# Second attention's projections as three fp32r terms, and matmuls without a use left out, in a two-layer decoder

## The chip, the cores and the metric

One Trainium2 chip, all 8 cores. Two cores share a batch element; there is no traffic between cores. The metric is the device time of the slowest core, in microseconds.

## The reference

A decoder with two layers, post-norm, D = 256, 512 tokens in each of 4 batch elements, a context of 64 tokens:

```python
x = _layernorm(x + _L0_attn_ref(x, ...))      # 16 heads, causal
x = _layernorm(x + _L0_xattn_ref(x, ctx, ctx, mask, ...))
x = _layernorm(x + _L0_ffn_ref(x, ...))       # shared + 8 experts, top 2, sqrt(softplus)
x = _layernorm(x + _L1_attn_ref(x, W, b))
x = _layernorm(x + _L1_xattn_ref(x, ctx, ctx, ...))  # window of 64 keys, rope
x = _layernorm(x + _L1_ffn_ref(x, ...))       # swiglu, shared + 8 experts, top 2

def _L1_attn_ref(x, W, b):                    # "the second attention"
    q, k, v = jnp.split(jnp.einsum('bsd,fd->bsf', x, W) + b, 3, axis=-1)
    attn = jax.nn.softmax(jnp.einsum('bik,bjk->bij', q, k) / k.shape[-1], axis=1)
    return jnp.einsum('bij,bjk->bik', attn, v)
```

The second attention has one head of 256 and its softmax runs over the queries.

## The kernel before

Each core computes the first layer for all 512 tokens of its batch element, in two halves of 256 tokens (h = 0, 1), since the second attention needs keys, values and queries of all. From the second attention's output on it keeps its own half only. One program per engine, synchronised by semaphores. The stages, by the profiled core's time: first attention (0 to about 110 us); the rest of the first layer for both halves (to 201); projections of the second attention (201.6 to 213.8); its scores, softmax and weighting (to 226.2); a cross attention in which 64 of the core's tokens take part and the norms around it (to 247.9); the second feed-forward, 36 chunks (to the end).

From the last quarter of the first attention to the projections the halves' programs are Python generators (`half(h)` on each engine), cut at each `yield`. `interleave` (L102) starts both and then advances one of them for each digit of the engine's string in `ORDER` (L89): "0" half 0, "1" half 1. What an engine does in which order there is thus a table written out by hand. Behind it each engine's program is straight code.

Feature-major data lives in `XT[h]` (two blocks of 128 features by 256 tokens, fp32). The norm's result X is turned by TensorE (`turn`, L523) into PSUM banks `m_[2]` and `m_[3]`; ScalarE copies block 0 to `XT` (`turned`, L914) and VectorE block 1 (`turned`, L1333). The projections `d_q` and `d_k` are four blocks of `feature_major` (L347), `d_v` two of `token_major` (L352), each two fp32 matmuls of 256 columns. The profile records every fp32 matmul as two instructions. ScalarE makes `qT` (L978), VectorE `kT` (L1501) and, with the bias, the values `v_d` (L1505).

Other stages already compute in three terms: an operand is split into a part in fp32r (`...h`) and the remainder (`...l`), and the products high x high, low x high and high x low are added up in PSUM. `tokh[h]` and `tokl[h]` hold the split tokens of the first feed-forward (`XTh`/`XTl` for half 0, the later `hmh`/`hml` for half 1), `f0h`/`f0l` its weights, which lie in the buffers `w13h`/`w13l` and `w2h`/`w2l` of the second one. ScalarE splits those weights in the first attention, one expert behind each group of exponentials from group 3 on (L999), GpSimd makes the remainders (L1159).

`keep_warm(n)` (L723 to L726) issues n bf16 matmuls of 512 columns into a spare PSUM bank; nobody reads them. It is called with 3 behind the second attention's scores, 16 behind its weighting, and with 6, 12, 2 and 14 in the cross attention: ahead of the scores (L771), behind them, ahead of the turn of the attended tokens (L796), and behind the output projection (L800). The first attention has fillers of its own (L444, L473), which stay.

The path of the cross attention: transposes L757, ScalarE copy L1023, projections L763, VectorE rope L1587 and L1592, scores L771, VectorE L1599 and L1601, ScalarE exponential L1026, transposes L776, ScalarE L1028, weighting L782, VectorE L1607 and L1609, transposes L796, ScalarE L1038, output projection L800, VectorE L1627 and the norm (L1569, L1571; GpSimd L1137, L1139; VectorE L1206), transposes L789, ScalarE and VectorE L1033 and L1615, first chunk L814.

Of the kernel before, what the change touches and what calls it, by code (L numbers as in the profile page):

```python
# [26 lines left out]
P = 128  # L27
# [45 lines left out]
def offsets(cols):  # L73
    at, out = 0, {}
    for name, n in cols.items():
# [21 lines left out]
    "dve": (  # L97
          "0010000010000101100000000111101010110100101000001000100010100110110100111110011101011011101110110001"
          "111"),
}  # L100


def interleave(engine, half):
# [4 lines left out]
    for h in ORDER[engine]:  # L108
# [13 lines left out]
                 "xt2_v": 1, "g_ls": 1, "g_a": 1, "g_b1": 1, "g_c": 1, "g_cmb": 1, "e_ct": 1,  # L122
                 "ln2_ag": 1, "ln2_done": 1, "xt3_v": 1, "d_k": 2, "d_va": 1},
    "dve_masked": {"x_sm": 2 * HN, "e_u": NE + 1},
# [4 lines left out]
HALF_DMAS = "x_in xt_in".split()  # L129
SEMS = """f0_hi f0_lo w_c w_c2 w_bc w_aq w_akv w_rows w_rows2 w_o w_b w_d ctx_in pen_in f0_in pen cast setup a_pad a_one a_bias dve_own0 dve_own1 dve_owna  # L130
a_tq a_tkv a_qr a_kr a_q2 a_kt a_k2 a_vt a_v a_s a_mx a_nt a_qm a_st a_ex a_keep a_pv a_ot a_sa a_sp a_sat
# [8 lines left out]
def decoder(nc, x, ctx_in, mask, weights, rows, cols, consts, b2rows, xt, f0, experts, out):  # L140
    with ExitStack() as ctx:
# [31 lines left out]
        f0h, f0l = first_layer(w13h, w2h), first_layer(w13l, w2l)  # L173
        tokh, tokl = (XTh, hmh), (XTl, hml)

        def both(name, shape, dt=F32):
# [74 lines left out]
        def at(h, name, n=1):  # L251

            return group[h][name], base[name] + n

        def w(name):
            a, b = WO[name]
            return W[:, a:b].rearrange("p (k n) -> p k n", k=KC)
# [29 lines left out]
        with nc.Block() as block:  # L287
# [54 lines left out]
            def _(pe):  # L342
                mm, tr = nc.tensor.matmul, nc.tensor.transpose

                def feature_major(dst, wt, m0, rhs):
                    for k in range(KC):
                        last = mm(dst, wt[:, k, m0:m0 + P], rhs[:, k, :], start=(k == 0), stop=(k == KC - 1))  # L347
                    return last
# [168 lines left out]
                def half(h):  # L517
# [152 lines left out]
                    pe.wait_ge(s["w_d"], 16)  # L670
                    for n, name in enumerate(("d_q", "d_k")):
                        for blk in range(KC):
                            if n or blk:
                                yield
                            feature_major(m_[n][:, blk * HALF:(blk + 1) * HALF], w(name), blk * P, XT[h])\
                                .then_inc(g["d_qk"], 1)
                    yield
                    for t in range(HN):
                        last = token_major(m_[2][:, t * D:(t + 1) * D], XT[h], t, w("d_v"))
                    last.then_inc(g["d_v"], 1)  # L680
# [41 lines left out]

                def keep_warm(n, spare=bank[3]):  # L723

                    for _ in range(n):
                        mm(spare[:, :], identb[:], causalb[:].unsqueeze(1).to_broadcast([P, 4, P]), start=True, stop=True)  # L726


                for j in range(NT):
# [10 lines left out]
                    last.then_inc(s["d_s"], 1)  # L740
                keep_warm(3, bank[5])
                for j in range(NT):
# [3 lines left out]
                    for t in range(HN):  # L746
                        last = mm(bank[4 + 2 * t][:, 0:D], ex[h][:, tk, t * P:(t + 1) * P], v_d[h][:, tk, :],
                                  start=(j == 0), stop=(j == NT - 1), skip_group_check=True)
                        if j == NT - 1:
                            last.then_inc(s["d_out"], 1)  # L750
                keep_warm(16)

# [14 lines left out]
                mm(bank[7][:, :], identb[:], windowb[:].unsqueeze(1).to_broadcast([P, 8, SK]), start=True, stop=False)  # L767
                keep_warm(6)
                pe.wait_ge(s["w_qt"], 2)
                for k in range(KC):  # L770
                    last = mm(bank[7][:, :], qw[:, k, :], kb[1][:, k, :, :], start=False, stop=(k == KC - 1))  # L771
                last.then_inc(s["w_s"], 1)
                keep_warm(12)
                pe.wait_ge(s["w_ex"], 1)
# [17 lines left out]
                turn_tokens(1, 1)  # L792
                keep_warm(2)
                pe.wait_ge(s["w_on"], 1)
# [6 lines left out]
                last.then_inc(s["w_out"], 1)  # L801
                keep_warm(14)

# [77 lines left out]
            def _(act):  # L881
# [27 lines left out]
                def half(h):  # L909
# [63 lines left out]
                    yield  # L973
                    turned(XT[h], "xt3_ps", "xt3_a")
                    for blk in range(KC):
# [15 lines left out]
                for n in range(GROUPS - NJ):  # L991
                    for i in range(HPT):
                        exponent(HPT * n + i)
                        if i == 2 and n % NJ == 2 and n > NJ:
                            turned_sums(n // NJ - 1)
                    if n >= FIRST_AT:
                        if n == FIRST_AT:
                            act.wait_ge(s["f0_in"], 32)
                        A(f0h[n - FIRST_AT], fbuf[:, n - FIRST_AT, 0:D], ACT.Copy).then_inc(s["f0_hi"], 1)  # L999
                interleave("act", half)  # L1000


# [62 lines left out]
            def _(pool):  # L1065
# [88 lines left out]
                for n in range(GROUPS - NJ):  # L1154
                    keep(n)
                    if n >= FIRST_AT:
                        e = n - FIRST_AT
                        pool.wait_ge(s["f0_hi"], e + 1)
                        pool.tensor_tensor(f0l[e], fbuf[:, e, 0:D], f0h[e].bitcast(F32), ALU.subtract).then_inc(s["f0_lo"], 1)  # L1159
                pool.wait_ge(s["w_c2"], 16)  # L1160
                interleave("pool", half)
# [31 lines left out]
            def _(v):  # L1193
# [133 lines left out]
                def half(h):  # L1327
# [168 lines left out]
                    yield  # L1496
                    turned(XT[h], "xt3_ps", "xt3_v")
                    for blk in range(KC):
# [314 lines left out]
```

## Time and profile before

| | us |
|---|---|
| median of 3 runs (lowest, highest) | 339.24 (336.43, 351.65) |
| the profiled execution's own time | 338.2 |
| its span on the slowest core, core 5 | 336.6 |
| spans of the other cores | 326.7 to 335.6 |
| TensorE matmul busy, core 5 | 297.9 (88%) |
| TensorE weight load / VectorE / ScalarE / GpSimd busy | 216.4 / 197.3 / 132.9 / 133.7 |
| share of the chain of waits: TensorE / VectorE / ScalarE / GpSimd | 69% / 12% / 4% / 2% |

The span runs from the first to the last instruction of a core; the execution's own time also holds what lies around it. "PEclk" is the clock that TensorE was granted, 1.00 being 2.4 GHz; it is read by stretch. The chain of waits is followed back from the last instruction, at each step to what released it. Busy shares alone say little here, because the stages have different limits and a filler counts as busy.

### The profile page before, as it was taken

The numbers are of one execution on the slowest core, as the hardware profiler recorded it, in microseconds if no ns is written. First come the engines' busy times: TensorE is split into PE (matmuls) and PEld (weight loads), VectorE is DVE, ScalarE is ACT, GpSimd is POOL, SyncE is SP. The second block draws the span as 40 slices with busy tenths as digits, with TensorE's granted clock in tenths as the row PEclk, the third lists the DMA queues.
The fourth block names the chain that finished last, engine by engine and source line by source line (L and its number), as shares of the span: only waits on it lengthen the run. The fifth ranks groups of instructions, "written<-read, shape, count | busy, mean of one in ns | idle before, by whom it ended". The sixth has DMA issues, their size and how long they took to land.

```text
span 336.6 us, 6681 instructions; the slowest of 8 cores (326.7 to 336.6 us)
## 1 busy us (share of the span) xinstructions
PE 297.9 (88%) x1880; PEld 216.4 (64%) x1880; DVE 197.3 (59%) x504; ACT 132.9 (39%) x326; POOL 133.7 (40%) x166
## 2 busy tenths in 40 slices
PE   2799999999999866999698988899898989999992
PEld 1354432434343745988587867775478979999991
DVE  2445513555651558675687874254338986766765
ACT  1011133445443024343657321320227657776760
POOL 3432201234343130004433011404028889999971
PEclk9969658999999978567999999999999999999998
DMA  6999100000000000000000024400005646656300
GB/s 147 312 283 319 43 0 0 3 3 2 0 1 2 1 2 0 0 2 1 0 2 2 2 64 155 142 0 3 0 0 155 187 137 187 187 186 188 97 18 31
DMA packets 13987, 24.10 MB, mean 72 GB/s; under 512 B 2104, under 2 KB 8320, under 8 KB 13568
## 3 DMA queue, kind: packets, MB, share of 16 engines
q1 hardware_dynamic: 13952, 23.68, 23.5%
q8 instruction: 17, 0.28, 0.3%
q14 instruction: 18, 0.15, 0.2%
HBM read 23.41 MB, written 0.26 MB: 70 GB/s over the span
## 4 chain that ended last, share of the span: by engine, by line
PE 69%; DVE 12%; issue 8%; ACT 4%; DMA 2%; POOL 2%; SPq 1%; DVEq 0%; POOLq 0%; ACTq 0%
PE psum L475 7%; PE psum L826 6%; PE psum L429 6%; PE psum L828 6%; PE psum L827 6%; PE psum L484 3%; PE psum L726 3%; PE psum L347 3%; PE psum L352 3%; PE psum L646 3%; PE psum L408 2%; PE psum L444 2%; PE psum L437 2%; PE psum L585 2%; PE psum L738 2%
## 5 line engine op out<-in xcount | busy, mean ns | idle before, releaser
L1164 POOL TENSOR_TENSOR w13l<-fbuf,w13h 128x512 fp32r<-128x512 f32 x36 | 47.6, 1325 | 17.6 <-ACT w13h L1007 16.4
L1303 DVE TENSOR_REDUCE nm<-psum 128x1 f32<-128x128 f32 (+3 forms) x64 | 28.4, 486 | 32.5 <-PE psum L437 32.5
L826 PE MATMUL psum<-XTh,w13h 128*128 128x256 f32 x140 | 39.7, 284 | 0.0
L827 PE MATMUL psum<-XTh,w13l 128*128 128x256 f32 x140 | 39.6, 283 | 0.0
L828 PE MATMUL psum<-XTl,w13h 128*128 128x256 f32 x140 | 39.6, 283 | 0.0
L429 PE MATMUL psum<-r_a 32*128 32x128 f32 (+3 forms) x128 | 37.5, 533 | 1.0 <-DVE nm L1303 0.5
L475 PE MATMUL psum<-r_a 32*128 32x512 f32 (+3 forms) x128 | 32.5, 520 | 0.7 <-ACT r_d L891 0.7
L1179 POOL TENSOR_TENSOR w2l<-fbuf,w2h 128x256 fp32r<-128x256 f32 x35 | 27.2, 781 | 0.6 <-ACT w2h L1013 0.6
L1686 DVE SCALAR_TENSOR_TENSOR r_c<-r_c,psum 128x256 f32<-128x256 f32 x36 | 15.2, 421 | 20.3 <-ACT r_c L1048 19.7
L827 PEld LDWEIGHTS psum<-XTh,w13l 128*128 128x128 f32 x140 | 26.9, 192 | 0.0
L828 PEld LDWEIGHTS psum<-XTl,w13h 128*128 128x128 f32 x140 | 26.9, 192 | 0.0
L826 PEld LDWEIGHTS psum<-XTh,w13h 128*128 128x128 f32 x140 | 26.9, 192 | 0.0
L1679 DVE TENSOR_TENSOR hml<-r_c,hmh 128x256 fp32r<-128x256 f32 x35 | 24.6, 702 | 0.4 <-ACT hmh L1055 0.3
L1048 ACT ACTIVATE r_c<-psum 128x256 f32<-128x256 f32 x36 | 13.8, 384 | 24.0 <-PE psum L828 20.5
L646 PE MATMUL psum<-fbuf,r_b 128*128 128x256 f32 x72 | 18.8, 388 | 4.6 <-DVE r_b L1476 4.6
L901 ACT ACTIVATE r_b<-psum 128x512 f32<-128x512 f32 (+1 forms) x32 | 14.8, 491 | 20.3 <-PE psum L475 19.9
L826 PE MATMUL psum<-w2h,hmh 128*128 128x256 f32 x70 | 20.1, 287 | 2.8 <-POOL w2l L1179 2.6
L1007 ACT ACTIVATE w13h<-fbuf 128x512 fp32r<-128x512 f32 x36 | 22.2, 622 | 0.0
L1082 POOL TENSOR_SCALAR_AFFINE_SELECT r_b<-r_b 128x256 f32<-128x256 f32 x16 | 6.5, 407 | 33.9 <-ACT r_b L901 33.9
L475 PEld LDWEIGHTS psum<-r_a 32*128 32x128 f32 x128 | 13.3, 194 | 10.4 <-issue 9.8
L429 PEld LDWEIGHTS psum<-r_a 32*128 32x128 f32 x128 | 16.1, 210 | 5.9 <-issue 5.4
L1090 POOL TENSOR_SCALAR veps<-mv 128x2 f32<-128x2 f32 x6 | 1.5, 252 | 46.1 <-DVE mv L1202 46.1
(265 smaller groups left out, 694.0 us busy)
## 6 DMA issues: line engine op xcount, KB each, us to landing
fbuf<-in_experts SPq DMA_DIRECT2D x36, 256.0 KB, 2.9
fbuf<-in_experts SPq DMA_DIRECT2D x36, 128.0 KB, 2.7
fbuf<-in_f SPq DMA_DIRECT2D x1, 2304.0 KB
W<-in_weights SPq DMA_DIRECT2D x1, 1544.0 KB, 22.0
W<-in_weights SPq DMA_DIRECT2D x1, 1280.0 KB, 11.2
W<-in_weights SPq DMA_DIRECT2D x1, 776.0 KB, 12.8
BR<-in_rows SPq DMA_DIRECT2D x1, 516.0 KB, 17.4
XT<-in_xt SPq DMA_DIRECT2D x2, 256.0 KB, 5.1
```

Source lines behind the costliest of these rows:

```text
L429: mm(bank[n % RING][:, 0:P * (g + 1)], Q2[t][heads(i), g * P:(g + 1) * P], K2[t][heads(i), 0:P * (g + 1)], start=True, stop=True)
L475: mm(bank[4 + m % RING][:, 0:S - P * kb_], K2[t][heads(i), P * kb_:P * (kb_ + 1)], Q2[t][heads(i), P * kb_:S], start=True, stop=True).then ...
L646: last = mm(m_[2 + n % 2][:, t * D:(t + 1) * D], hx[h][:, n % 2, t * P:(t + 1) * P], fbuf[:, n, D:2 * D], start=True, stop=True)
L826: mm(dst, lh, rh, start=start, stop=False, skip_group_check=True)
L827: mm(dst, ll, rh, start=False, stop=False, skip_group_check=True)
L828: return mm(dst, lh, rl, start=False, stop=stop, skip_group_check=True)
L1007: A(w13h[:, c % N13], raw13[:, c % NR], ACT.Copy).then_inc(s["f_13h"], 1)
L1164: pool.tensor_tensor(w13l[:, c % N13], raw13[:, c % NR], w13h[:, c % N13].bitcast(F32), ALU.subtract)\
L1179: pool.tensor_tensor(w2l[:, c % N2], raw2[:, c % NR], w2h[:, c % N2].bitcast(F32), ALU.subtract)\
L1303: V.tensor_reduce(nm[t % 2][:, at_:at_ + 1], bank[n % RING][:, 0:cols], AX.X, ALU.max)\
L1679: V.tensor_tensor(hml[:, c % NM, :], hmF[:, c % NM, :], hmh[:, c % NM, :].bitcast(F32), ALU.subtract)\
L1686: own.mark(V.scalar_tensor_tensor(hsF[:, k % 2, :], hsF[:, k % 2, :], 1.0, h13[:, 0:HALF], ALU.add, ALU.mult))
```

## The change

Two things. First, `d_q`, `d_k` and `d_v` are computed in three fp32r terms. Their weights are split once, in the first attention: ScalarE copies one matrix to fp32r behind each of the groups 2, 5 and 8 (having waited for the last weight load before the first), GpSimd subtracts. `d_q` and `d_k` get buffers of their own (`d_h`, `d_l`), `d_v` lies in the second and third slot of `w2h`/`w2l`. The turned tokens go straight to `tokh[h]` as fp32r instead of to `XT[h]`; VectorE makes the remainders `tokl[h]` from PSUM (two subtractions, each a step of its own in `half`), and the first block of `d_q` waits for them before its third term. VectorE's order string gets two steps more for each half. Second, `keep_warm` and its six calls (53 matmuls) are gone. Nothing else computed changes.

```diff
@@ VectorE's order string
-          "0010000010000101100000000111101010110100101000001000100010100110110100111110011101011011101110110001"
-          "111"),
+          "0010000010000101100000000111101010110100101000001000100010100110110100111110011101011011101110010100"
+          "11111"),
@@ decoder
+        d_h, d_l = sb("d_h", [P, 2, 512], F32R), sb("d_l", [P, 2, 512], F32R)
+
+        def d_parts(i):
+            if i == 2:
+                return [r[:, 1:1 + KC, :] for r in (w2h, w2l)]
+            return [r[:, i].rearrange("p (k n) -> p k n", k=KC) for r in (d_h, d_l)]
@@ TensorE, half
                     pe.wait_ge(s["w_d"], 16)
-                    for n, name in enumerate(("d_q", "d_k")):
+                    pe.wait_ge(s["d_lo"], 3)
+                    xh, xl = tokh[h], tokl[h]
+                    for n in range(2):
+                        wh, wl = d_parts(n)
                         for blk in range(KC):
                             if n or blk:
                                 yield
-                            feature_major(m_[n][:, blk * HALF:(blk + 1) * HALF], w(name), blk * P, XT[h])\
-                                .then_inc(g["d_qk"], 1)
-                    yield
+                            dst = m_[n][:, blk * HALF:(blk + 1) * HALF]
+                            w_at = slice(blk * P, (blk + 1) * P)
+                            for k in range(KC):
+                                mm(dst, wh[:, k, w_at], xh[:, k, :], start=(k == 0), stop=False, skip_group_check=True)
+                                mm(dst, wl[:, k, w_at], xh[:, k, :], start=False, stop=False, skip_group_check=True)
+                            if n == 0 and blk == 0:
+                                pe.wait_ge(*at(h, "xt3_lo", KC))
+                            for k in range(KC):
+                                last = mm(dst, wh[:, k, w_at], xl[:, k, :], start=False, stop=(k == KC - 1), skip_group_check=True)
+                            last.then_inc(g["d_qk"], 1)
+                    yield
+                    vh, vl = d_parts(2)
                     for t in range(HN):
-                        last = token_major(m_[2][:, t * D:(t + 1) * D], XT[h], t, w("d_v"))
...
-                keep_warm(3, bank[5])
...
-                keep_warm(16)
...
-                keep_warm(6)
...
-                keep_warm(12)
...
-                keep_warm(2)
...
-                keep_warm(14)
@@ ScalarE, first attention, behind group n
+                    if n % 3 == 2 and n < 9:
+                        if n == 2:
+                            act.wait_ge(s["w_d"], 16)
+                        A(d_parts(n // 3)[0], w(("d_q", "d_k", "d_v")[n // 3]), ACT.Copy).then_inc(s["d_hi"], 1)
@@ GpSimd, first attention, behind group n
+                    if n % 3 == 2 and n < 9:
+                        wh, wl = d_parts(n // 3)
+                        pool.wait_ge(s["d_hi"], n // 3 + 1)
+                        pool.tensor_tensor(wl, w(("d_q", "d_k", "d_v")[n // 3]), wh.bitcast(F32), ALU.subtract).then_inc(s["d_lo"], 1)
@@ VectorE, half (ScalarE's turned goes to tokh[h] too)
-                    turned(XT[h], "xt3_ps", "xt3_v")
+                    turned(tokh[h], "xt3_ps", "xt3_v")
+                    v.wait_ge(*at(h, "xt3_v"))
+                    V.tensor_tensor(tokl[h][:, 1, :], m_[3][:, 0:HALF], tokh[h][:, 1, :].bitcast(F32), ALU.subtract)\
+                        .then_inc(g["xt3_lo"], 1)
+                    yield
+                    v.wait_ge(*at(h, "xt3_a"))
+                    V.tensor_tensor(tokl[h][:, 0, :], m_[2][:, 0:HALF], tokh[h][:, 0, :].bitcast(F32), ALU.subtract)\
+                        .then_inc(g["xt3_lo"], 1)
```

On TensorE, the projections of half 1 begin behind the turn of its tokens (L523). Before, with the scores (L738), the first fillers (L726) and the weighting (L747) behind them:

```order
L523 MATMUL psum<-K,X 128x128 x4
L347 MATMUL psum<-XT,W 128x256 x8
L352 MATMUL psum<-W,XT 128x256 x4
L738 MATMUL psum<-r_a 128x256 x16
L726 MATMUL psum<-causalb,identb 128x512 x3
L747 MATMUL psum<-r_a,r_d 128x256 x8
```

Now, the turn and the first block and a half of `d_q` (`d_h` and `d_l` are the split weights, `hmh` and `hml` the split tokens of half 1):

```order
L530 MATMUL psum<-K,X 128x128 x4
L688 MATMUL psum<-hmh,d_h 128x256
L689 MATMUL psum<-hmh,d_l 128x256
L688 MATMUL psum<-hmh,d_h 128x256
L689 MATMUL psum<-hmh,d_l 128x256
L693 MATMUL psum<-hml,d_h 128x256 x2
L688 MATMUL psum<-hmh,d_h 128x256
L689 MATMUL psum<-hmh,d_l 128x256
```

Two fp32 matmuls per block have become six in fp32r; the wait for the remainders stands ahead of the first L693.

On TensorE from the weighting (L747) to the cross attention's turn of the attended tokens (L796), before:

```order
L747 MATMUL psum<-r_a,r_d 128x256 x8
L726 MATMUL psum<-causalb,identb 128x512 x16
L757 MATMUL psum<-K,X 128x64 x2
L763 MATMUL psum<-XT,W 128x64 x8
L767 MATMUL psum<-windowb,identb 128x512
L726 MATMUL psum<-causalb,identb 128x512 x6
L771 MATMUL psum<-kb,qw 128x512 x2
L726 MATMUL psum<-causalb,identb 128x512 x12
L776 MATMUL psum<-K,r_c 128x128 x4
L782 MATMUL psum<-vb,r_c 64x34 x8
L789 MATMUL psum<-K,X 128x128 x2
L726 MATMUL psum<-causalb,identb 128x512 x2
```

Now the same place, and on to the output projection (L812) and the last turn (L802):

```order
L763 MATMUL psum<-r_a,r_d 128x256 x8
L772 MATMUL psum<-K,X 128x64 x2
L778 MATMUL psum<-XT,W 128x64 x8
L782 MATMUL psum<-windowb,identb 128x512
L785 MATMUL psum<-kb,qw 128x512 x2
L789 MATMUL psum<-K,r_c 128x128 x4
L795 MATMUL psum<-vb,r_c 64x34 x8
L802 MATMUL psum<-K,X 128x128 x2
L808 MATMUL psum<-K,r_a 128x64 x2
L812 MATMUL psum<-W,r_a 64x256 x2
L802 MATMUL psum<-K,X 128x128 x2
```

Every L726 is gone and nothing has moved: the useful instructions stand in the same order as before, with nothing between them.

On VectorE around the projections, before: L1464 adds half 1's last result, L1501 makes keys (half 0, then half 1), L1505 values, L1333 copies the turned tokens of half 1.

```order
L1488 COPY cmbT<-psum 8x256
L1333 COPY XT<-psum 128x256
L1464 SCALAR_TENSOR_TENSOR X<-psum,X 128x512
L1199 BN_STATS stats<-X 128x6 x2
L1202 BN_AGGR mv<-stats 128x2 x2
L1206 TENSOR_SCALAR X<-X,mv,rstd 128x256 x2
L1501 TENSOR_SCALAR r_a<-psum,BC 128x256 x2
L1505 TENSOR_TENSOR r_a<-psum,BR 128x512
L1333 COPY XT<-psum 128x256
```

Now the same place; L1518 and L1522 are the remainders, L1352 the conversion to fp32r, L1527 the keys, L1531 the values:

```order
L1507 COPY cmbT<-psum 8x256
L1352 CAST XTh<-psum 128x256
L1518 TENSOR_TENSOR XTl<-psum,XTh 128x256
L1522 TENSOR_TENSOR XTl<-psum,XTh 128x256
L1483 SCALAR_TENSOR_TENSOR X<-psum,X 128x512
L1218 BN_STATS stats<-X 128x6 x2
L1221 BN_AGGR mv<-stats 128x2 x2
L1527 TENSOR_SCALAR r_a<-psum,BC 128x256
L1225 TENSOR_SCALAR X<-X,mv,rstd 128x256 x2
L1527 TENSOR_SCALAR r_a<-psum,BC 128x256
L1531 TENSOR_TENSOR r_a<-psum,BR 128x512
L1352 CAST hmh<-psum 128x256
```

Half 0's two remainders stand ahead of the add for half 1, and its first key block has moved ahead of half 1's normalise (L1225).

## Rows read from the trace of the kernel before

**Rows 1.** The page: first line, TensorE's clock and DMA's busy share in 40 slices.
```profile
span 336.6 us, 6681 instructions; the slowest of 8 cores (326.7 to 336.6 us)
...
PEclk9969658999999978567999999999999999999998
DMA  6999100000000000000000024400005646656300
```

**Rows 2.** The chain of waits, core 5: start us, us on the chain, what.
```profile
208.37 3.69 PE psum L347 x16
212.06 1.74 PE psum L352 x8
...
221.88 0.65 PE psum L726 x3
...
226.19 3.45 PE psum L726 x16
...
230.42 1.97 PE psum L763 x16
...
233.97 1.96 PE psum L771 x4
235.93 2.59 PE psum L726 x12
238.52 0.52 PE psum L776 x4
...
239.86 1.10 PE psum L782 x16
...
242.80 1.05 PE psum L800 x4
243.85 3.13 PE psum L726 x14
```

**Rows 3.** The timeline, core 5: start us, busy us, instructions, [idle before, releaser].
```profile
223.93 0.35 DVE L1557 TENSOR_SCALAR r_a<-r_a,rinv 128x256 f32<-128x256 f32 x1
...
228.32 0.41 DVE L1206 TENSOR_SCALAR X<-X,mv,rstd 128x256 f32<-128x256 f32 x1
...
233.46 0.36 DVE L1592 TENSOR_TENSOR qw<-qwa 128x64 f32<-128x64 f32 x2
...
237.62 0.63 ACT L1026 ACTIVATE r_c<-r_b 128x512 f32<-128x512 f32 x1 [7.34 <-DVE r_b L1601]
...
246.39 0.41 DVE L1206 TENSOR_SCALAR X<-X,mv,rstd 128x256 f32<-128x256 f32 x1 [1.20 <-POOL rstd L1139]
```

**Rows 4.** Windows, core 5: busy PE, PEld, DVE, ACT, POOL (count); PEclk, DMA share, GB/s.
```profile
122.10:125.40 3.30, 3.30 (x11) 2.32 (x9) 0.73 (x2) 0.95 (x2) 0.40 (x1) 0.50 0.00 0
...
129.00:132.20 3.20, 1.52 (x35) 1.39 (x36) 2.89 (x5) 0.92 (x2) 0.00 (x0) 1.00 0.00 0
132.40:149.30 16.90, 15.15 (x63) 13.86 (x63) 11.85 (x22) 6.78 (x12) 0.00 (x0) 0.50 0.00 1
159.70:226.20 66.50, 58.45 (x311) 48.90 (x310) 43.26 (x134) 27.85 (x63) 15.06 (x14) 1.00 0.14 46
280.00:300.00 20.00, 20.00 (x169) 20.00 (x168) 13.98 (x32) 14.23 (x39) 18.80 (x20) 1.00 0.65 192
```

**Rows 5.** The timeline of core 5 in the first attention and between the halves' projections.
```profile
83.42 0.92 ACT L901 ACTIVATE r_c<-psum 128x384 f32<-128x384 f32 x2
...
207.71 0.41 DVE L1333 COPY XT<-psum 128x256 f32<-128x256 f32 x1
...
211.17 1.67 ACT L1007 ACTIVATE w13h<-fbuf 128x512 fp32r<-128x512 f32 x3
```

**Rows 6.** The chain of waits, core 5: the same instructions at either clock.
```profile
136.79 1.55 PE psum L585 x8
...
145.48 3.65 PE psum L352 x8
...
154.39 0.81 PE psum L585 x8
```

More of the change, by code:

```diff
@@ L122 @@
                  "xt2_v": 1, "g_ls": 1, "g_a": 1, "g_b1": 1, "g_c": 1, "g_cmb": 1, "e_ct": 1,
-                 "ln2_ag": 1, "ln2_done": 1, "xt3_v": 1, "d_k": 2, "d_va": 1},
+                 "ln2_ag": 1, "ln2_done": 1, "xt3_v": 1, "xt3_lo": KC, "d_k": 2, "d_va": 1},
     "dve_masked": {"x_sm": 2 * HN, "e_u": NE + 1},
@@ L129 @@
 HALF_DMAS = "x_in xt_in".split()
-SEMS = """f0_hi f0_lo w_c w_c2 w_bc w_aq w_akv w_rows w_rows2 w_o w_b w_d ctx_in pen_in f0_in pen cast setup a_pad a_one a_bias dve_own0 dve_own1 dve_owna
+SEMS = """d_hi d_lo f0_hi f0_lo w_c w_c2 w_bc w_aq w_akv w_rows w_rows2 w_o w_b w_d ctx_in pen_in f0_in pen cast setup a_pad a_one a_bias dve_own0 dve_own1 dve_owna
 a_tq a_tkv a_qr a_kr a_q2 a_kt a_k2 a_vt a_v a_s a_mx a_nt a_qm a_st a_ex a_keep a_pv a_ot a_sa a_sp a_sat
@@ L674, in half @@
                                 yield
-                            feature_major(m_[n][:, blk * HALF:(blk + 1) * HALF], w(name), blk * P, XT[h])\
-                                .then_inc(g["d_qk"], 1)
+                            dst = m_[n][:, blk * HALF:(blk + 1) * HALF]
[8 more added lines that the diff above has]
+                            last.then_inc(g["d_qk"], 1)
                     yield
+                    vh, vl = d_parts(2)
                     for t in range(HN):
-                        last = token_major(m_[2][:, t * D:(t + 1) * D], XT[h], t, w("d_v"))
+                        dst, toks = m_[2][:, t * D:(t + 1) * D], slice(t * P, (t + 1) * P)
+                        for k in range(KC):
+                            mm(dst, xh[:, k, toks], vh[:, k, :], start=(k == 0), stop=False, skip_group_check=True)
+                            mm(dst, xh[:, k, toks], vl[:, k, :], start=False, stop=False, skip_group_check=True)
+                            last = mm(dst, xl[:, k, toks], vh[:, k, :], start=False, stop=(k == KC - 1), skip_group_check=True)
                     last.then_inc(g["d_v"], 1)
@@ L721, in _ @@
                 interleave("pe", half)
-                def keep_warm(n, spare=bank[3]):
-                    for _ in range(n):
-                        mm(spare[:, :], identb[:], causalb[:].unsqueeze(1).to_broadcast([P, 4, P]), start=True, stop=True)
                 for j in range(NT):
@@ L973, in half @@
                     yield
-                    turned(XT[h], "xt3_ps", "xt3_a")
+                    turned(tokh[h], "xt3_ps", "xt3_a")
                     for blk in range(KC):
```

## The prediction, made before the changed kernel was run

> **What bounds the kernel now.** I read the page first. Its first line and clock row [rows 1] show a span of 336.6 us on the slowest core (the fastest has 326.7), and TensorE's clock at 5 to 8 tenths in the slices from 118 to 160 us and at 9 in each slice behind them. The profiled execution took 338.2 us, so 1.6 us lie outside the span; the median of the three runs, 339.24 us, is 1.0 us above it. My sum is made against 338.2.
>
> Then the chain of waits, from the second attention on [rows 2]. It stays on TensorE nearly throughout: projections, scores (until 221.88), weighting, and then the matmuls without a use (L726) as links of the chain, the larger ones 0.65, 3.45, 2.59 and 3.13 us. A filler that stands in the chain looks like pure cost. What it really costs is read from the instruction for which the next useful matmul would wait anyway [rows 3]. And what it buys is read from the granted clock [rows 4], which has two levels in this trace, 1.00 (2.4 GHz) and 0.50 (1.2 GHz). On core 5 it was 0.50 in 122.1 to 125.4 us, after a stretch in which TensorE mostly waited; 1.00 again in 129.0 to 132.2, behind dense 256-column projections; 0.50 in 132.4 to 149.3, where TensorE is recorded busy for 15.15 of 16.90 us, but for the most part with transposes and matmuls of 34 columns. So a busy TensorE does not keep the clock by itself; what fell silent ahead of the drops was the long, dense matmul. The cross attention behind the second attention has the same short steps, and today 50 fillers lie between them.
>
> **1. The projections in three terms.** Per half the old form issues 24 records (16 of L347, 8 of L352), in 3.69 + 1.74 = 5.43 us [rows 2]. The new form issues 36 fp32r matmuls. The feed-forward stage runs 169 such in 20.00 us [rows 4], 0.118 us each, so 36 take 4.26 us: 1.17 us saved per half. Half 1 starts on half 0's end, but the copy that it needs (DVE XT L1333, 0.41 us at 207.71, [rows 5]) stands on VectorE behind half 0's value step; I keep 0.7 of the first 1.17. In half 1 VectorE now makes two remainders (two PSUM passes, 0.41 us each like that copy). TensorE has four matmuls (0.47 us) to run before it needs both, so it waits about 0.35 us: 0.8 left. Sum: -1.5 us; bounds -2.3 (nothing lost) and 0 (each half waits for both remainders, 0.82, and for a conversion as well).
>
> **2. Splitting the weights early.** Three ScalarE copies of 128x512 into fp32r, 1.67 us for three [rows 5], and three GpSimd subtractions enter the first attention behind groups 2, 5 and 8. ScalarE waits there for the last weight load; that is issued last on SyncE's queue, but the transfer row of the page is empty from the sixth slice (42 us) on [rows 1], and group 2's last exponentials end near 60 us, so it waits for nothing. Behind group 8 the next exponentials follow at once (83.42, no idle [rows 5]), so a copy of 0.56 pushes them; ScalarE has idle time after each pair, which takes part of it back. I take +0.5 us; bounds 0 and 1.7 (all three on the path). GpSimd mostly waits for ScalarE there: nothing; if that cover were gone, the causal mask and with it the weighting would be late by up to the same 1.7.
>
> **3. The fillers, clock unchanged.** Three at 221.88: without them the weighting starts 0.65 us earlier. Its sixteen records fill 222.53 to 226.19, the last four start at 226.19 - 3.66/4 = 225.3, and the value it needs is ready at 223.93 + 0.35 = 224.3 [rows 2, 3], so all 0.65 counts. Sixteen at 226.19 end at 229.64, while the normalised X is ready at 228.32 + 0.41 = 228.73; TensorE starts some 0.14 us behind VectorE (233.82 to 233.97, [rows 2, 3]): 0.77 gained. Six ahead of L771: VectorE's qw ends at 233.82, so 0. Twelve end at 238.52, ScalarE's exponential at 238.25: 0.13. Two: nothing visible. Fourteen end at 246.98, the normalised X at 246.80: 0.04. Sum: -1.6 us. Of the 21.6 us behind the second attention the fillers hold over 9 in the chain, yet they cost 0.9 of it.
>
> **4. The clock in the cross attention.** Without fillers TensorE is idle from 225.5 to about 228, and then has short steps with waits of 0.5 to 3 us between them. The steps on the path are L763 1.97, L771 1.96, L776 0.52, L782 1.10, L800 1.05 [rows 2], 6.60 us; three more of two transposes each I estimate at 0.3 by the 0.52 of L776's four: 7.5 us. What the low clock does to such steps is in the chain: eight records of L352 take 3.65 us at 0.50 and 1.74 at 1.00; eight of L585 (34 columns, bound by the weight load) 1.55 and 0.81 [rows 2, 6]. So each step doubles, and all at the low level would add 7.5 us. Not all will: the clock stays up for a while after dense work (it was still up in 129.0 to 132.2 us, with 1.52 of 3.20 us busy [rows 4]), so L763 may pass at 1.00 on some cores; and L771, 3.9 us of dense 512-column work once slow, may bring the clock back for L776 and L782, as the dense stretch of 122.1 to 125.4 did. I take off one of the two, 1.8 us: +5.7 us; bounds 0 and 7.5.
>
> The Trainium skill ("TensorE: Matmul & The Clock Gate", the section on HAM oscillation) has it that the clock is lost by long idle gaps between bursts of matmuls. By that rule alone the gaps here are short enough that the clock could hold, and the time would be rival B's. The trace speaks against it: at 132.4 to 149.3 the clock was low under a TensorE that hardly idled [rows 4].
>
> **5. The clock at the start of the feed-forward.** The first fp32r chunks meet a low clock and win it back, as the projections did in 122.1 to 125.4 (3.3 us at 0.50, all of it busy) [rows 4]. Half of some 3 us is lost: +1.4 us, and nothing behind gives it back, since the stage is dense (20.00 of 20.00 us busy, [rows 4]). Bounds 0 and 3.4 (twice that time low).
>
> **Sum.** -1.5 + 0.5 - 1.6 + 5.7 + 1.4 = +4.5 us; 338.2 + 4.5 = 342.7 us, 1.0% above the median shown. What a measurement of this kernel can tell from no change is about 2%, 6.8 us: so this is a forecast of "within 2%, on the slow side".
>
> **The rivals.**
> A, the forecast: 342.7 us; by itself 340 to 346.
> B, the clock holds. The 512-column L771, the scores ahead and the first chunks behind would have to be enough. For it: in 159.7 to 226.2 the clock never fell on this core [rows 4], though that stretch has waits too. Against it: [rows 4]. Then 338.2 - 1.5 + 0.5 - 1.6 = 335.6 us. This is the case on the fast side; it decides if L763 and L782 both run at 1.00.
> C, the clock is low from the first transpose to well into the feed-forward: all 7.5, and 3.4 at the start, with 1.5 us for ScalarE in the first attention: 338.2 - 1.5 + 1.5 - 1.6 + 7.5 + 3.4 = 347.5 us, 2.4% slower than the median. For it: the slowest of eight cores sets the time, and each has its own luck with the clock. It passes 2% once the clock costs over 10 us in all. Against it: L771 and the dense start.
> D, the three terms give nothing, because the remainders hold every block: A without its 1.5, 344.2 us. For it: both remainders read PSUM on VectorE, which also carries the keys; against it: only the first block waits for them.
>
> **How the numbers follow.** A 0.55, B 0.13, C 0.22, D 0.10. A and D lie within 2%, apart from a tail of each above 346; B is 1.1% faster and becomes "faster by over 2%" only if the measurement adds luck: 0.04. Slower by over 2%: most of C and the tails, 0.24. Within: 0.72. The range goes from B's 336 to a little beyond C, 348.5.
>
> **What would show it.** Right: in the windows between the second attention's end and the feed-forward's first chunk the granted clock reads 0.50 for most of the stretch, L763 near 3.9 us and L782 near 2.2 us, and the distance from the end of the weighting to the first chunk (21.7 us from 226.19 to 247.88) becomes about 26.5. The projections of half 1 end about 1.5 us earlier than before. Wrong: these steps keep 1.97 and 1.10 us (B); or the clock is low beyond the second chunk (C); or the waits at the first block of each half exceed 0.8 us (D).

## The result, and the profile after

The changed kernel takes 344.33 us (median of 10 runs, lowest 343.69), the kernel before 339.4 us in the same series. The ratio is 1.0164, 95% interval 1.013 to 1.0199: slower by 5.6 us (4.4 to 6.8). In some executions of either kernel the cores of a die ran at a lower clock and the time was up to 30 us longer; the ratios here leave these out. It moved the way that was forecast, with 342.7 us predicted, and for the forecast's main reason, the clock. Three smaller terms were off, and the size of the main one came out right partly by luck.

The page of the changed kernel, first line, TensorE's busy time and its clock in 40 slices, beside [rows 1]:

```profile
span 343.3 us, 6645 instructions; the slowest of 8 cores (334.3 to 343.3 us)
...
PE 294.8 (86%) x1851; PEld 218.8 (64%) x1851; DVE 198.5 (58%) x508; ACT 134.5 (39%) x329; POOL 137.5 (40%) x169
...
PEclk9969858999999997586999989985558999999998
```

The 5 5 5 in slices 28 to 30 (from 232 us) are new: before, every slice behind 160 us read 9, but for an 8 in the last. The rest of the row has its old shape. The two traces can't be laid over each other by their times, since the cores reach the end of the first layer at 191.7 to 201.6 us before and at 193.7 to 200.3 us after, by the luck of their clocks in the first attention. So I divided each core's trace at five events (the first layer's last matmul, first score of the second attention, end of its weighting, first chunk of the feed-forward, TensorE's last matmul) and worked the lengths out of the instructions' starts and ends. In us, with the number of cores of 8:

| | layer 1 to scores | scores to weighting's end | to the first chunk | feed-forward |
|---|---|---|---|---|
| before | 13.12 (7), 14.81 (1) | 11.45 | 21.69 | 82.70 |
| after | 12.02 (5), 13.1 to 13.2 (3) | 11.45 | 26.7 to 27.0 | 84.0 to 84.2 (6), 85.9 and 86.3 (2) |
| difference, a typical core | -1.10 | 0 | +5.22 | +1.45 |

The sum is +5.6 us. Where a core has 14.8 before, or 13.1 to 13.2 after, in the first column, a stretch of 3.4 us at the low clock (a "drop" below) lies in its projections. The slowest core of the profiled execution (core 3, 343.3 us) has that and the 85.9, which is why the profiled execution (344.85 us) stands 6.65 above the 338.2 of before.

I read the loss on core 4, a typical one. Windows of the changed kernel, core 4, divided where its granted clock changes (columns as in [rows 4]):

```profile
212.30:223.80 11.50, 10.84 (x48) 8.89 (x48) 4.80 (x13) 3.12 (x8) 1.56 (x2) 1.00 0.39 103
226.30:236.50 10.20, 8.07 (x23) 4.98 (x23) 2.47 (x10) 0.28 (x1) 2.65 (x4) 0.50 0.00 0
236.50:240.00 3.50, 0.82 (x5) 0.42 (x4) 1.70 (x3) 0.75 (x2) 0.00 (x0) 0.99 0.00 0
240.00:253.60 13.60, 8.44 (x40) 6.32 (x40) 3.96 (x14) 1.65 (x6) 0.78 (x2) 0.50 0.00 1
253.60:273.60 20.00, 19.11 (x160) 18.94 (x159) 16.11 (x40) 13.37 (x36) 16.17 (x16) 1.00 0.55 149
```

The clock holds to the end of the weighting (223.79), falls 2.5 us later (2.0 to 4.2 on the eight cores), comes back for 3.5 us behind the cross attention's scores, falls again, and is won back 2.9 us into the feed-forward, which begins at 250.71. The chain of waits on the same core, which answers to [rows 2]:

```profile
227.73 3.66 PE psum L778 x16
...
232.95 3.75 PE psum L785 x4
...
239.16 0.64 PE psum L789 x4
...
240.62 1.91 PE psum L795 x16
...
244.50 1.95 PE psum L812 x4
...
249.53 0.67 PE psum L802 x2
...
250.71 0.55 PE psum L825
```

Query projections 3.66 for 1.97, scores 3.75 for 1.96, weighting of the values 1.91 for 1.10, output projection 1.95 for 1.05: 5.19 us more in four steps. The return of the clock at 236.5 fell on waits for VectorE and ScalarE and saved only the four transposes (0.64; core 3, where the clock did not come back, has 1.10).

### The profile page after: what moved, and what is told of

Read it like the earlier page. It is cut to its first block, busy times and chain, and to the rows that moved or that the text cites. A ratio compares the mean times of both kernels' runs of the same rounds, so it can differ in the third digit from the quotient of the medians.

```text
span 343.3 us, 6645 instructions; the slowest of 8 cores (334.3 to 343.3 us)
## 1 busy us (share of the span) xinstructions
PE 294.8 (86%) x1851; PEld 218.8 (64%) x1851; DVE 198.5 (58%) x508; ACT 134.5 (39%) x329; POOL 137.5 (40%) x169
## 4 chain that ended last, share of the span: by engine, by line
PE 67%; DVE 13%; issue 9%; ACT 4%; POOL 2%; DMA 2%; DVEq 1%; SPq 1%; POOLq 0%; ACTq 0%
PE psum L482 7%; PE psum L837 6%; PE psum L839 6%; PE psum L838 6%; PE psum L436 6%; PE psum L491 3%; PE psum L415 3%; PE psum L653 2%; PE psum L444 2%; PE psum L592 2%; PE psum L755 2%; DMA W<-in_weights 2%; PE psum L451 2%; PE psum L359 2%; PE psum L785 1%
## 5 line engine op out<-in xcount | busy, mean ns | idle before, releaser
L837 PE MATMUL psum<-XTh,w13h 128*128 128x256 f32 x140 | 40.6, 290 | 0.0
L838 PE MATMUL psum<-XTh,w13l 128*128 128x256 f32 x140 | 40.3, 288 | 0.0
L839 PE MATMUL psum<-XTl,w13h 128*128 128x256 f32 x140 | 40.3, 288 | 0.0
L838 PEld LDWEIGHTS psum<-XTh,w13l 128*128 128x128 f32 x140 | 27.7, 198 | 0.0
L837 PEld LDWEIGHTS psum<-XTh,w13h 128*128 128x128 f32 x140 | 27.7, 198 | 0.0
L839 PEld LDWEIGHTS psum<-XTl,w13h 128*128 128x128 f32 x140 | 27.6, 197 | 0.0
L482 PEld LDWEIGHTS psum<-r_a 32*128 32x128 f32 x128 | 13.5, 198 | 10.4 <-issue 9.8
L838 PE MATMUL psum<-w2h,hml 128*128 128x256 f32 x70 | 19.8, 283 | 0.0
L839 PE MATMUL psum<-w2l,hmh 128*128 128x256 f32 x70 | 19.8, 283 | 0.0
## 6 DMA issues: line engine op xcount, KB each, us to landing
W<-in_weights SPq DMA_DIRECT2D x1, 1544.0 KB, 22.6
W<-in_weights SPq DMA_DIRECT2D x1, 776.0 KB, 13.1
```

The source lines that it names most:

```text
L482: mm(bank[4 + m % RING][:, 0:S - P * kb_], K2[t][heads(i), P * kb_:P * (kb_ + 1)], Q2[t][heads(i), P * kb_:S], start=True, stop=True).then ...
L837: mm(dst, lh, rh, start=start, stop=False, skip_group_check=True)
L838: mm(dst, ll, rh, start=False, stop=False, skip_group_check=True)
L839: return mm(dst, lh, rl, start=False, stop=stop, skip_group_check=True)
```

## The experiments

Time alone tells little here: an execution's time is that of the slowest of eight cores, and those start the stage in question up to 10 us apart. So each is read by the four lengths.

**e1, the terms alone** (the changed kernel with all six calls of `keep_warm` back):

```diff
+                keep_warm(3, bank[5])
...
+                keep_warm(16)
...
+                keep_warm(6)
...
+                keep_warm(12)
...
+                keep_warm(2)
...
+                keep_warm(14)
```

> The changed kernel with all 53 fillers back, so only the three-term projections and the early split differ from before. Theory (the fillers held the clock, the terms are harmless): the stretch from half 0's last expert bias matmul to the scores stays 12.02 us on cores whose clock is high there (before 13.12), the stretch from the weighting's end to the feed-forward's first chunk is back at 21.69 with the clock at 1.00, and the feed-forward at 82.70; time 1.1 us below before (ratio 0.997). Rival (the shorter, split projections leave the clock low behind them): the cross attention stays near 26.9 us although the fillers are back, ratio 1.01 or more.

Its four executions took 338.86 (the profiled one), 339.21, 352.74 and 368.66 us, too far apart for a ratio; before 338.59 (median of 17). The lengths: 12.02 (13.1 to 13.2 on three cores), 11.45, 21.69 on three cores but 22.9 to 23.2 on five, 82.69. The three terms are worth their 1.10, and on five cores one drop of the clock costs 1.2 to 1.5. Windows of e1, core 1:

```profile
230.00:238.70 8.70, 7.24 (x42) 3.81 (x42) 3.48 (x11) 1.95 (x5) 0.77 (x2) 1.00 0.00 0
238.70:242.10 3.40, 3.28 (x8) 1.33 (x9) 1.17 (x4) 0.00 (x0) 0.00 (x0) 0.50 0.00 0
```

Output projection and fillers run at half clock for 3.4 us. The fillers are those of before, at the same places. What differs ahead of them is the form of the projections and the arrival, 1.1 us earlier.

**e2, the fillers alone taken out** (the kernel before without its 53):

```diff
-                keep_warm(16)
```

and the other five calls likewise.

> The kernel before without its 53 fillers; projections in fp32 as before. Theory: cross attention 26.9 us, feed-forward 84.1 or more, everything ahead unchanged: 5.2 + 1.4 = 6.6 us more than before, 1.1 more than the full change (ratio 1.02). Rival (terms and fillers together make the loss): less than half of it, under 3 us.

344.67 us, ratio 1.0215 (1.0171 to 1.0258). Lengths 13.12 (14.8 on three cores), 11.45, 24.9 to 25.6 (mean 25.4, not the 26.9 expected), 84.0 to 84.2 on four cores and 85.9 to 86.3 on four. So the fillers' going makes the loss by itself, 3.7 us in the cross attention and 1.3 to 3.6 behind it. Chain of e2, core 3 (query projections, scores, weighting, output projection):

```profile
225.57 2.54 PE psum L756 x16
229.68 3.77 PE psum L763 x4
...
237.37 1.90 PE psum L773 x16
...
241.25 1.95 PE psum L790 x4
```

The query projections pass in part at the high clock (2.54); in the changed kernel they no longer do on seven of eight cores (3.66), 1.1 us on this pair of cores, and 26.9 against 25.4 over the whole stage. The clock fell 4.2 to 5.0 us behind the weighting here and 2.0 to 4.2 in the changed kernel, though TensorE's instructions are the same in both from the scores on; what sets the moment is not shown.

**e4, only the three fillers behind the scores taken out** of the kernel before, and **e12** below, which tests the reason found:

```diff
-                keep_warm(3, bank[5])
```

> The kernel before without the three fillers behind the scores alone. The prediction's step: scores to the weighting's end 11.45 - 0.65 = 10.80 us. Rival (TensorE waits instead for VectorE, whose fourth maximum stands ahead of the second value scaling): 11.45 as before, with a new wait of about 0.5 us inside the weighting.

Its two executions took 336.43 and 337.82 us. 13.12 (14.8 on two cores), 11.45, 21.69, 82.70: nothing gained, where the forecast had 0.65. Timeline of e4, core 0:

```profile
219.43 1.03 PE L746 MATMUL psum<-r_a,r_d 128*128 128x256 f32 x4
219.70 0.69 DVE L1562 TENSOR_REDUCE nmax<-psum 128x1 f32<-128x512 f32 x1 [0.50 <-PE psum L738]
...
220.57 0.35 DVE L1556 TENSOR_SCALAR r_a<-r_a,rinv 128x256 f32<-128x256 f32 x1
...
221.07 2.83 PE L746 MATMUL psum<-r_a,r_d 128*128 128x256 f32 x12 [0.61 <-DVE r_a L1556]
```

The weighting does start 0.65 us earlier. But its second group needs the second value scaling (220.57), and VectorE's program has that behind the fourth maximum (219.70). TensorE waits 0.61 us for it, and the end stays.

**e3, the terms with fillers trimmed** to what fits into the waits (0, 12, 6, 11, 2, 13):

```diff
-                keep_warm(3, bank[5])
-                keep_warm(16)
+                keep_warm(12)
...
-                keep_warm(12)
+                keep_warm(11)
...
-                keep_warm(14)
+                keep_warm(13)
```

(against e1).

> The changed kernel with fewer fillers back: 0, 12, 6, 11, 2, 13 instead of 3, 16, 6, 12, 2, 14. Theory: what was cut stood beyond the next useful matmul's operands, so the cross attention takes 21.69 - 0.94 = 20.75 us, the clock stays at 1.00, and the time is 2.0 us below before (ratio 0.994). Rival (the clock needs all of them): the clock falls to 0.50 somewhere in the cross attention, which then takes over 22 us.

338.5 us, ratio 0.9993 (0.9964 to 1.0022). 12.02, 11.45, 21.25 on three cores and 22.6 on five, 82.70. The five have one drop of 3.4 us again, but at another place than in e1: 5.4 to 5.9 us behind the weighting and not 16.1 to 16.6. Windows of e3, core 1, up to the fall and in the drop:

```profile
218.00:223.40 5.40, 4.49 (x30) 2.92 (x29) 2.23 (x7) 0.28 (x1) 2.87 (x5) 1.00 0.02 5
223.40:226.80 3.40, 3.40 (x9) 1.43 (x7) 1.74 (x8) 0.00 (x0) 0.77 (x2) 0.50 0.00 0
```

On all five, TensorE had waited for no more than 0.52 us at a stretch between the weighting and the fall. What it had run there was twelve fillers, and then two transposes and the query projections with their 64 columns.

With the clock up, the stage is 0.44 us shorter than before and not 0.94. Part of the rest is on GpSimd. Its timeline before (core 5) and in e3 (core 2):

```profile
227.26 0.23 POOL L1137 TENSOR_SCALAR veps<-mv 128x1 f32<-128x1 f32 x1 [11.60 <-DVE mv L1571]
227.64 0.57 POOL L1139 TENSOR_TENSOR rstd<-veps,K 128x1 f32<-128x1 f32 x1
```

```profile
218.64 0.23 POOL L1163 TENSOR_SCALAR veps<-mv 128x1 f32<-128x1 f32 x1 [11.00 <-DVE mv L1608]
219.31 0.57 POOL L1165 TENSOR_TENSOR rstd<-veps,K 128x1 f32<-128x1 f32 x1 [0.44 <-POOL veps L1163]
```

0.44 us between two instructions that followed each other in 0.15. This gap, at the first such pair behind the weighting, is 0.44 to 0.45 on every core in all eleven traces with the three terms and 0.15 on every core in the three without (before, e2, e4); the next two pairs keep 0.15 in all. What makes it was not tried and stays open.

**e8, the same arrival as before** (e1 with five fillers between projections and scores):

```diff
+                        pe.wait_ge(*at(1, "d_va"))
+                        keep_warm(5, bank[5])
```

> The terms-only kernel with five more fillers between half 1's projections and the scores, 1.1 us in the chain, so that all that follows comes as late as before. Theory (with the full fillers the cross attention lies so near to the point where the clock falls that 1.1 us earlier against the clock's decisions is enough on some cores): 21.69 us on all cores or nearly all, as before. Rival (the fp32r projections themselves leave the clock nearer to falling): low stretches in the cross attention on about five of eight cores again, 23.1 us there.

One execution, 336.35 us: 13.1 (14.2 on one core), 11.37, 21.69, 82.69, and no drop behind the weighting on any core. That fits the earlier arrival as the cause in e1, but the five matmuls also make the stretch denser, so the run does not separate the two. What follows does in part.

**e9 and e11, single fillers in the remaining gaps** (one kernel, measured twice; against e3):

```diff
@@ behind the first transposes
+                keep_warm(1)
@@ behind the transposes of the exponentials
+                keep_warm(3)
@@ behind the turn of the attended tokens
+                keep_warm(1)
```

> The trimmed kernel with five fillers more, in gaps where TensorE waits: 1 behind the first transposes, 3 behind the weights' transposes, 1 behind the turn of the attended tokens. Theory (more long matmuls in the waits keep the clock up at any alignment): 1.00 throughout and 21.3 to 21.8 us on all cores, the feed-forward 82.70; time 1.3 us below before (ratio 0.996). Rival (the clock falls for the one long gap behind the weighting, whatever stands later): 22.6 us stay on the cores that had them.

> The kernel with the three terms, the trimmed fillers and single fillers in the remaining gaps (e9_gaps_filled) once more, in more rounds. My theory: the stages behind the first layer take 12.02, 11.45, 21.25 and 82.7 us on every core whose clock is up, together 1.5 us less than in the kernel before (13.12, 11.45, 21.69, 82.70), and the slowest core of eight follows it: ratio about 0.995. Rival: the time of a whole run is set by the clock's luck in the first layer, whose spread over the cores (191.7 to 202 us at the end of the first layer) hides the 1.5 us: ratio 0.998 to 1.002.

e9: 336.53 us, ratio 0.9979 (0.9914 to 1.0044). e11: 337.16 us, 0.9953 (0.9924 to 0.9981). 12.02, 11.45, 21.25, 82.7 on every core whose projections have no drop, and no drop behind the weighting on any of the 16 cores profiled, though the arrival is as early as in e1. So filling the gaps is enough at this arrival, and at the still earlier one of e12. Of the five added fillers one alone, that behind the first transposes, stands ahead of the place where e3 lost the clock on five cores; in e9 no core lost it there. Windows of e9, core 4, from the weighting's end to the first chunk:

```profile
218.06:239.34 21.28, 19.20 (x104) 9.69 (x101) 9.25 (x31) 2.66 (x8) 4.43 (x9) 1.00 0.00 1
```

**e12, the value scaling first** (against e9, on VectorE):

```diff
                 for j in range(NT + 2):
+                    if j == NT - 1:
+                        over_sum(j - 2)
                     if j < NT:
...
-                    if j >= 2:
+                    if j >= 2 and j != NT - 1:
                         over_sum(j - 2)
```

> e9_gaps_filled with one change of order on VectorE: the second value scaling ahead of the fourth maximum. My theory of why the three fillers behind the scores cost nothing (TensorE's second group of the weighting waits for a value scaling that stands behind the fourth maximum): the second to fourth groups of four then start at 214.6, 215.6 and 216.6 us on the core where they start at 215.23 to 217.4 now, so scores to the weighting's end take 10.95 us instead of 11.45, all else the same, ratio 0.993 to before. Rival 1: the scaling delays the fourth maximum and with it the last exponential, 11.45 or up to 11.8. Rival 2: the 0.5 us earlier arrival costs the clock again: one low stretch on some cores between the weighting and the first chunk, 21.25 there becomes 22.6.

335.76 us, ratio 0.9912 (0.9882 to 0.9942), the fastest version of this study. 10.79 in the second column (0.66 less, a gain larger by 0.16 than expected), the rest as in e9, and no drop behind the weighting on any core; two cores have one in the projections (13.24). Timeline of e12, core 4:

```profile
218.43 0.35 DVE L1597 TENSOR_SCALAR r_a<-r_a,rinv 128x256 f32<-128x256 f32 x1
218.48 2.75 PE L769 MATMUL psum<-r_a,r_d 128*128 128x256 f32 x12
218.75 0.69 DVE L1605 TENSOR_REDUCE nmax<-psum 128x1 f32<-128x512 f32 x1
```

The scaling now stands ahead of the maximum, and the weighting runs on without the wait. The maximum is no later for it. So the 0.65 of the forecast is there once VectorE's order lets it through.

**e6, e7, e5: how few fillers hold the clock?** The changed kernel with 12 fillers behind the weighting (e6), with 12 there and 13 behind the output projection (e7), and with 14 behind the output projection alone (e5), one execution each:

```diff
@@ behind the weighting, e6 and e7
+                keep_warm(12)
@@ behind the output projection, e7
+                keep_warm(13)
@@ behind the output projection, e5
+                keep_warm(14)
```

> The changed kernel with 12 fillers behind the weighting alone. My theory: the clock falls some us after the last long dense matmuls, so the fillers put the fall off by their own length and no more: the query projections keep 1.97 us, scores 3.75, weighting of the values 1.89, output projection 1.94, the stretch to the first chunk 25.2 us (26.9 in the changed kernel), the feed-forward 84.1. Rival: what loses the clock is the one long silence behind the weighting, and with it filled the dense scores hold the clock: 21.5 to 22 us and 82.7.

> The changed kernel with 12 fillers behind the weighting and 13 behind the output projection, the two places that are cheapest at full clock. My theory: the fall is put off as in e6_sixteen_only, the second group runs at the low clock (13 x 0.43 = 5.6 us, of which 3 are hidden) and gives the clock back ahead of the first chunk: 26.5 us to the first chunk, the feed-forward 82.7. Rival: two groups are enough to hold the clock: 21.25 and 82.7.

> The changed kernel with only the fourteen fillers behind the output projection back. Theory (each filler holds the clock for what follows it): the cross attention stays at the low clock, near 26.9 us, but the feed-forward starts at 1.00 and takes 82.7 us instead of 84.1 to 86.3. Rival (the feed-forward's loss comes from data that arrive late at a low-clock start, not from its own clock): 84 us or more stay.

e6: 345.13 us; 25.0 to 25.9 to the first chunk, feed-forward 84.0 to 84.2 on three cores and 85.9 on five. Its chain on core 1 (query projections, scores):

```profile
229.87 1.98 PE psum L785 x16
...
233.41 3.77 PE psum L792 x4
```

Here the clock fell at 232.1, 6.0 us behind the weighting's end (5.4 to 7.5 on the eight cores, 2.0 to 4.2 in the changed kernel): twelve fillers, 2.7 us, put the fall off by about 3.5 and bought one step. e7: 341.37 us; 25.7 to 26.2, and 82.7 on all eight. e5: 344.37 us; 27.5 to 28.6, and 82.7 on all eight. Chain of e5, core 4:

```profile
248.23 5.03 PE psum L749 x14
...
254.00 0.35 PE psum L832
254.36 0.12 PE psum L833
```

The fillers run at the low clock there, 5.03 us for 3.13 [rows 2], and hold the first chunk up by 1.3 us over the changed kernel (mean of the cores), where no delay had been expected; in return the chunk starts at the high clock (0.12 us a matmul, not 0.21), which saves 1.3 to 3.6 us. Either group alone is a bad bargain or an even one, and the two together still lose to the kernel before. The kernels that kept every step fast on all eight cores (before, e4, e8, e9, e10, e12) all have fillers at five places or more behind the weighting; e1 and e3 have five too, and lost the clock once on five cores.

**e10, the first layer's cross attention filled too** (against e9):

```diff
+                    def fill_bank(b, n):
+                        for _ in range(n):
+                            mm(b[:, H * (DH + 1):512], identb[:], causalb[:, 0:120].unsqueeze(1).to_broadcast([P, 2, 120]),
+                               start=True, stop=True)
...
+                        fill_bank(m_[3 - b_ // 2], 6 if b_ == 0 and h == 0 else 3)
```

> The kernel of e9_gaps_filled with short fillers (240 columns, into the unused columns of a bank) ahead of each transpose of weights in the first layer's cross attention, where every core runs at 0.50 for 13 to 17 us: six at the first, three at each other, 27 in all. Theory (long matmuls, not busy time, hold the clock): the low stretch near 132 to 149 us goes or shrinks, and the first layer ends 4 us or more earlier; ratio 0.985. Rival (the stage is held by VectorE's maxima and subtractions, and TensorE's clock costs nothing there): the stretch before the projections is as long as before, or longer by the fillers.

Windows of e9, core 1, and then of e10, core 2, in the first layer's cross attention:

```profile
130.20:144.00 13.80, 12.76 (x55) 11.81 (x55) 10.27 (x19) 5.50 (x10) 0.00 (x0) 0.51 0.01 1
```

```profile
137.00:154.10 17.10, 16.32 (x104) 14.78 (x103) 11.18 (x38) 7.89 (x16) 3.56 (x5) 0.80 0.00 0
```

From the start of the first attention's last exponential to the first layer's end, e10 is at the low clock for 3.4 to 13.7 us of a core (mean 8.1; 23.0 in e9) and takes 85.7 us (mean of the cores) where e9 takes 89.1 and the kernel before 89.2: 3.4 us gained in that stage, less than the 4 expected. The whole, 340.24 us, ratio 1.0003 (0.988 to 1.0127), does not show it: its four executions took 335.0, 339.6, 340.88 and 361.43 us, too wide a spread to tell, and six cores get a drop in the second attention's projections instead (13.2 in the first column). Whether it can be had together with e12 stays open.

## Why the prediction was right, and where it was wrong

1. **The projections: -1.5 forecast, -1.10 measured.** Of it, half 0 gave 0.37 where I kept 0.7. Timeline of the changed kernel, core 4, at the end of half 0's values and the start of half 1:

```profile
204.18 0.73 DVE L1225 TENSOR_SCALAR X<-X,mv,rstd 128x256 f32<-128x256 f32 x2 [0.21 <-POOL rstd L1107]
...
204.53 0.28 PE L702 MATMUL psum<-w2h,XTl 128*128 128x256 f32 x1
...
205.17 0.63 PE L530 MATMUL psum<-K,X 128*128 128x128 f32 x4 [0.36 <-DVE X L1225]
...
206.74 0.36 PE L688 MATMUL psum<-hmh,d_h 128*128 128x256 f32 x1 [0.94 <-DVE hmh L1352]
...
207.33 0.47 PE L693 MATMUL psum<-hml,d_h 128*128 128x256 f32 x2
```

Half 0 ends at 204.8, but half 1's X is normalised only at 204.91, and TensorE waits for it. I had looked at the copy behind the turn and not at the norm ahead of it. Half 1 gave 0.73 (forecast 0.8); the wait for the remainders, forecast at 0.35, hardly shows between the fourth matmul (207.16) and the first third-term one (207.33).

2. **The early split: +0.5 forecast, 0 measured.** Behind groups 5 and 8 the next group's exponentials start 0.51 us late, as forecast, but the group behind that is on time again; behind group 2 nothing moves. On cores whose clock is up, the starts of the first and the last group are 58.65 us apart in both traces. I had it that ScalarE's idle time gives back a part; it gives back all. The value was taken inside its bounds (0 to 1.7) without a row for it.

3. **The fillers' own time: -1.6 forecast, -0.44 measured.** This step failed. The 0.65 of the three fillers was worked out from TensorE and the first scaling alone; the second scaling, behind a maximum on VectorE, was what the weighting waited for (e4, e12). Of the other 0.94, e3 and e9 show 0.44 with the clock up. 0.3 goes into GpSimd's gap, which lies on the chain. The 0.13 behind the scores was never there: the four transposes started at 238.40 before too, 0.15 us behind the exponential's end [rows 3], and they take 0.63 in both.

4. **The clock in the cross attention: +5.7 forecast, 5.22 + 0.44 = 5.66 measured.** The size is right by luck, since the way to it was not. I had 7.5 for everything at half speed and took off 1.8, because the query projections might pass at the high clock or the scores might bring it back. On the typical core the projections did not pass so, and the return behind the scores came but saved 0.46, on four transposes, and nothing of the weighting. About half of what made 7.5 too high is that the steps did not double: the four big ones grew by 5.19 together, where doubling them would give 6.08, and the short transposes by about 0.5 (what is left of the 5.66) and not 1.4, the 0.46 included.

5. **The start of the feed-forward: +1.4 forecast, 1.45 measured** on six cores, and 3.2 and 3.6 on two, near C's bound of 3.4. Since the slowest core makes the time, this tail counts in the profiled execution.

The sum by the measured terms, the early split's 0 among them, is -1.10 + 0 - 0.44 + 5.66 + 1.45 = +5.6, by the forecast's +4.5. B, the clock holds, fell: no core of the changed kernel, of e2, e5, e6 or e7 had its scores at the high clock throughout (3.4 to 3.8 us for 1.96). D fell with the remainders' wait. Of C two cores show the feed-forward's part.

The Trainium skill ("TensorE: Matmul & The Clock Gate", the section on HAM oscillation) names long idle gaps between bursts as what loses the clock. The measurement goes against this as the only condition, since rival B, which rested on it, fell: the waits ahead of the falls were 2.0 to 3.0 us in the changed kernel, and in e3 the clock fell on five cores with none over 0.52. Filling even these gaps did keep the clock behind the weighting (e9, e11, e12: 24 of 24 cores), so waits count. But at 130.2 to 144.0 us of e9 it is 0.51 with TensorE busy for 12.76 of 13.80 us, on transposes and 34-column matmuls, and dense filler matmuls among these raised it (e10, 0.80). So the kind of the work counts beside the waits. Whether it is the narrow matmuls or the transposes no run here separates.

## What to carry to other kernels

A matmul without a use that stands in the chain may cost nothing and hold the clock: price it by the instruction that the next useful matmul waits for, and price its going by the steps behind it at half clock. Trim such fillers to their waits and spread them over every gap, rather than keep them at one or two places. Before a gain on one engine is counted, look at the second and third thing that it will wait for, in the order in which the other engines' programs have them.

## What was not expected of the hardware

The clock depends on more than the stretch itself. With the same fillers and an arrival 1.1 us earlier, five of eight cores had one drop of 3.4 us (e1); with trimmed ones it fell on five cores though TensorE had waited for no more than 0.52 us at a stretch (e3); cores of one execution reach the first layer's end up to 10 us apart with the same program. The low clock returned to high behind 3.8 us of dense scores while TensorE then waited (0.82 of 3.50 us busy, at 0.99), and it fell again afterwards. The halved clock makes these steps 1.7 to 1.9 times as long, not twice.
